# Rests of the edges' first-layer rows in PSUM, their second part on ScalarE, bucket one-hots compared in PSUM

### Which function is being tuned?

```python
x_p, x_f = x[past], x[future]
flow_fwd = concatenate([x_f, x_p, edge_attr], axis=1)
flow_bwd = concatenate([x_p, x_f, edge_attr], axis=1)
h = relu(concatenate([flow_fwd, flow_bwd], axis=0) @ Wf1 + bf1)      # 2 x 103125 rows of 64
flow_total = segment_sum(h @ Wf2 + bf2, concatenate([future, past]), num_segments=3125)
x = layernorm(x + mlp(flow_total))
...
msgs = x[src]                                                         # second layer
neigh_mean = segment_sum(msgs, dst) / maximum(segment_sum(1, dst), 1)
x = layernorm(x + relu(concatenate([x, neigh_mean]) @ W + b))
```

### What was edited?

The rest (ReLU less its first part) overwrites its PSUM bank instead of going to an SBUF tile; ScalarE makes the second part from it, after the copy of `A`; VectorE makes the third part from PSUM and `hid2`. TensorE takes a bank of `pre` again when the third part of its former tile is made. In the prologue, VectorE compares the turned buckets where TensorE left them in PSUM, and ScalarE copies them to SBUF after that.

```diff
-    hid_rest = sb("hid_rest", [P, UNITS, 2, HID])
...
+    s_hid2 = sem("second_parts_made")
...
 
         def turned_buckets(q):
             w = BLOCKS[q][1]
-            act.wait_ge(s_bkT, q + 1)
+            act.wait_ge(s_bhot, q + 1)
             if q >= 2:
                 act.wait_ge(s_pl, q - 1)
             nc.scalar.activation(bucketT[:, q % 2, 0:w], ps_small[:, TURN:TURN + w], ACT.Copy).then_inc(s_bkTc, 1)
...
             nc.scalar.activation(hid1[:, k % 3, 0:n, :, 0:HID],
                                  ps_pre[k % 2][:, 0:n * P].rearrange("p (c h f) -> p c h f", h=2, f=HID), ACT.Relu).then_inc(s_hid1, 1)
 
+        def second_part(k):
+            n = len(cells(k))
+            act.wait_ge(s_rest, k + 1)
+            nc.scalar.activation(hid2[:, k % 3, 0:n, :, :], ps_pre[k % 2][:, 0:n * P].rearrange("p (c h f) -> p c h f", h=2, f=HID),
+                                 ACT.Copy).then_inc(s_hid2, 1)
+
         def copy_A(k):
             s, j0, nj = TILES[k]
             w = a_width(s)
...
             if 1 <= k <= NT:
                 first_part(k - 1)
                 copy_A(k - 1)
+                second_part(k - 1)
 
         for q, (j0, nj) in enumerate(CHUNKS):
             w = nj * P
...
 
         def bucket_hots(q):
             j0, w = BLOCKS[q]
-            dve.wait_ge(s_bkTc, q + 1)
+            dve.wait_ge(s_bkT, q + 1)
             v.tensor_tensor(bhot[:, q % 2, 0:NB * w].rearrange("c (b j) -> c b j", b=NB),
-                            bucketT[:, q % 2, 0:w].rearrange("c (a j) -> c a j", a=1).to_broadcast([P, NB, w]),
+                            ps_small[:, TURN:TURN + w].rearrange("c (a j) -> c a j", a=1).to_broadcast([P, NB, w]),
                             bucket_no[:, 0:NB].rearrange("c (b a) -> c b a", a=1).to_broadcast([P, NB, w]), ALU.is_equal).then_inc(s_bhot, 1)
 
         def bases(q):
...
         def rest_of(k):
             n = len(cells(k))
             dve.wait_ge(s_hid1, k + 1)
-            if k:
-                dve.wait_ge(s_hid3, k)
-            v.scalar_tensor_tensor(hid_rest[:, 0:n, :, :], ps_pre[k % 2][:, 0:n * P].rearrange("p (c h f) -> p c h f", h=2, f=HID), 0.0,
-                                   hid1[:, k % 3, 0:n, :, 0:HID], ALU.max, ALU.subtract).then_inc(s_rest, 1)
-
-        def second_part(k):
+            made = ps_pre[k % 2][:, 0:n * P].rearrange("p (c h f) -> p c h f", h=2, f=HID)
+            v.scalar_tensor_tensor(made, made, 0.0, hid1[:, k % 3, 0:n, :, 0:HID], ALU.max, ALU.subtract).then_inc(s_rest, 1)
+
+        def third_part(k):
             n = len(cells(k))
-            dve.wait_ge(s_rest, k + 1)
-            if k >= 3:
-                dve.wait_ge(s_dst, k - 2)
-            mark(v.tensor_copy(hid2[:, k % 3, 0:n, :, :], hid_rest[:, 0:n, :, :]))
-            return chain[0]
-
-        def third_part(k, after):
-            n = len(cells(k))
-            dve.wait_ge(s_chain, after)
-            v.tensor_tensor(hid3[:, k % 3, 0:n, :, :], hid_rest[:, 0:n, :, :], hid2[:, k % 3, 0:n, :, :], ALU.subtract).then_inc(s_hid3, 1)
+            dve.wait_ge(s_hid2, k + 1)
+            v.tensor_tensor(hid3[:, k % 3, 0:n, :, :], ps_pre[k % 2][:, 0:n * P].rearrange("p (c h f) -> p c h f", h=2, f=HID), hid2[:, k % 3, 0:n, :, :], ALU.subtract).then_inc(s_hid3, 1)
 
         def add_src(k):
             s, j0, nj = TILES[k]
...
                 rest_of(k - 1)
             if k + 2 < NT:
                 hots(k + 2, 1)
-            if 1 <= k <= NT:
-                after = second_part(k - 1)
             if 2 <= k <= NT + 1:
                 add_src(k - 2)
             if 1 <= k <= NT:
-                third_part(k - 1, after)
+                third_part(k - 1)
 
 
         dve.wait_ge(s_acc, NT)
...
             w = BLOCKS[q][1]
             pe.wait_ge(s_home, min(2, q + 1))
             pe.wait_ge(s_bkTc, q + 1)
+            pe.wait_ge(s_bhot, q + 1)
             home_b = home_b0[:, :] if q == 0 else home_bn[:, q - 1, :]
             nc.tensor.matmul(ps_small[0:NB, FIRST:FIRST + w], home_b, ident[0:w, 0:w], start=True, stop=True)
-            pe.wait_ge(s_bhot, q + 1)
             for j in range(NB):
                 last = nc.tensor.matmul(ps_small[0:NB, COUNT:COUNT + w], strip[:, NB - 1 - j:2 * NB - 1 - j], bhot[:, q % 2, j * w:(j + 1) * w],
                                         start=j == 0, stop=j == NB - 1)
...
             n = len(cells(k))
             pe.wait_ge(s_rowTc, k + 1)
             if k >= 2:
-                pe.wait_ge(s_rest, k - 1)
+                pe.wait_ge(s_hid3, k - 1)
             for c, (h, i, jb, j) in enumerate(cells(k)):
                 to = ps_pre[k % 2][:, c * P:(c + 1) * P]
                 for t in range(PARTS):
...
             if n >= 2:
                 pe.wait_ge(s_neic, n - 1)
             else:
-                pe.wait_ge(s_rest, NT)
+                pe.wait_ge(s_hid3, NT)
             for j in range(NB):
                 if n == 0 and j in [a for a, c in LN1]:
                     pe.wait_ge(s_xp, [a for a, c in LN1].index(j) + 1)
```

### What did one profiled run look like?

How to read it: one execution, slowest core, us unless ns; L and a number is a source line. 1 busy time by engine, 2 the same in 40 slices (tenths; PEclk the granted TensorE clock), 3 DMA queues, 4 the chain that set the end, 5 groups by cost and what they waited for, 6 DMA issues and landing times.

```text
span 1273.1 us, 45100 instructions
## 1 busy us (share of the span) xinstructions
PE 1026.3 (81%) x18475; PEld 965.8 (76%) x18475; DVE 968.2 (76%) x3462; ACT 574.4 (45%) x1030; POOL 831.0 (65%) x817
## 2 busy tenths in 40 slices
PE   4585619997868987888679877999988998988896
PEld 3473419997868977888679877999988998986555
DVE  7688868977766886697568667988998987886614
ACT  2540005564534544555346544665655665664110
POOL 2777777777777777777777777777777777400000
PEclk9556659998988998899789988999999999999597
DMA  5371012203211321322033103231211111102270
GB/s 207 105 268 30 21 28 76 67 20 96 71 36 49 82 52 35 81 61 62 14 83 79 42 15 88 65 79 47 48 37 37 36 23 40 26 14 116 123 238 16
DMA packets 129229, 86.28 MB, mean 68 GB/s; under 512 B 57108, under 2 KB 126203, under 8 KB 128632
## 3 DMA queue, kind: packets, MB, share of 16 engines
q1 hardware_dynamic: 101916, 69.51, 18.6%
q0 software_dynamic: 25792, 13.26, 4.6%
q10 hardware_dynamic: 1308, 0.55, 0.2%
HBM read 39.42 MB, written 43.82 MB: 65 GB/s over the span
## 4 chain that ended last, share of the span: by engine, by line
POOL 62%; issue 20%; PE 12%; DVE 4%; DMA 1%; ACT 1%; POOLq 0%; DVEq 0%; SPq 0%; ACTq 0%
POOL placed L556 62%; PE bank L1356 3%; PE bank L1257 1%; PE bank L1261 1%; PE bank L1259 1%; PE bank L1340 1%; PE bank L1331 1%; PE bank L1286 1%; PE bank L1238 1%; PE bank L1292 1%; DVE hot L953 1%; DMA place_list<-place_i 0%; PE bank L1400 0%; PE bank L1270 0%; ACT hid L657 0%
## 5 line engine op out<-in xcount | busy, mean ns | idle before, releaser
L556 POOL DMA_INDIRECT placed<-rows,places x797 | 817.0, 1025 | 260.8 <-issue 242.5
L953 DVE TENSOR_SCALAR hot<-number,tile 128x128 bf16<-128x128 uint16 x1800 | 352.5, 271 | 41.5 <-DMA tile<-placed 41.5
L647 ACT ACTIVATE hotT<-bank 128x1024 bf16<-128x1024 bf16 (+2 forms) x229 | 231.5, 1011 | 265.7 <-PE bank L1238 262.7
L1257 PE MATMUL bank<-V,hotT 128*128 128x128 bf16 x2700 | 305.4, 223 | 0.0
L1259 PE MATMUL bank<-U,hotT 128*128 128x128 bf16 x2700 | 304.1, 222 | 0.0
L1261 PE MATMUL bank<-Cw,rowT 128*128 128x128 bf16 x2700 | 303.1, 222 | 0.0
L962 DVE SCALAR_TENSOR_TENSOR hid_rest<-bank,hid 128x512 f32<-128x512 f32 (+2 forms) x229 | 155.7, 680 | 109.2 <-ACT hid L657 103.6
L657 ACT ACTIVATE hid<-bank 128x512 bf16<-128x512 f32 (+2 forms) x229 | 136.0, 594 | 224.9 <-PE bank L1261 212.5
L1286 PE MATMUL bank<-hid,hot 128*128 128x64 bf16 (+1 forms) x2700 | 121.1, 195 | 123.0 <-DVE hid L976 108.9
L1286 PEld LDWEIGHTS bank<-hid,hot 128*128 128x128 bf16 x2700 | 99.9, 99 | 128.3 <-DVE hid L976 113.3
L1257 PEld LDWEIGHTS bank<-V,hotT 128*128 128x128 bf16 x2700 | 195.1, 100 | 0.3
(11 more groups left out here) (210 smaller groups left out, 979.4 us busy)
## 6 DMA issues: line engine op xcount, KB each, us to landing
blocks_out<-A SPq DMA_DIRECT2D x30, 490.0 KB
A<-blocks_out SPq DMA_DIRECT2D x6, 2450.0 KB, 14.8
placed<-fill SPq DMA_DIRECT2D x9, 1600.0 KB, 12.8
tile<-placed SPq DMA_DIRECT2D x222, 64.0 KB
placed<-rows,places POOLq DMA_INDIRECT x797
ea_in<-in_edge_attr_dram SPq DMA_DIRECT2D x19, 184.0 KB
ea_in<-in_edge_attr_dram SPq DMA_DIRECT2D x11, 176.0 KB
ea_in<-in_edge_attr_dram SPq DMA_DIRECT2D x3, 192.0 KB
```

The source lines that it names most:

```text
L556: pool.indirect_dma_start(out=placed, in_=rows[:, m % RR, c, :], in_offset=None, out_offset=bass.IndirectOffsetOnAxis(ap=index, axis=0)).t ...
L647: nc.scalar.activation(hotT[:, k % 2, 0:2 * n * P], ps_hotT[k % 2][:, 0:2 * n * P], ACT.Copy).then_inc(s_hotTc, 1)
L953: ins = v.tensor_scalar(hot[:, k % RH, side, c, :], number[:, at:at + P], who, None, ALU.is_equal)
L1257: nc.tensor.matmul(to, hotT[:, k % 2, c * P:(c + 1) * P], V[:, j, t, :], start=c == 0 and t == 0, stop=False)
```

### How fast was the old version?

| what | value |
|---|---|
| time, median of 3 runs | 1274.64 us (1272.3 to 1276.39) |
| the profiled execution's own time, and its span | 1276.09 us, 1273.1 us |
| busy: TensorE, VectorE, ScalarE, GpSimd | 1026.3, 968.2, 574.4, 831.0 us |
| chain of waits, by engine | GpSimd 62%, issue 20%, TensorE 12%, VectorE 4% |
| L556, scatters of GpSimd: records, busy, mean | 797, 817.0 us, 1025 ns |
| an L556 scatter with nothing beside it, and the gap before the next | 0.96 us, 0.30 us |
| VectorE waits for a tile of scattered rows, 200 to 400, 400 to 600, 600 to 800, 800 to 1062 us | 7.1, 12.9, 14.5, 0 us |
| VectorE per tile of 4 cells: L962 rest, L970 cast, L976 third part | 689, 440, 693 ns |

### Faster or slower?

Run time went down by 3.3%.

The time fell from 1274.36 to 1231.71 us (medians of 4 runs each): the ratio is 0.9673, 95% interval 0.9661 to 0.9685. The profiled execution has a span of 1228.5 us, 44.6 us less than before.

A forecast was written before the change was run, and what follows sets the result against it. It took GpSimd's series of 806 scatters to bound the kernel up to about 1057 us. Gains of 13 + 14 + 3 = 30 us gave 1244 us, between 1228 and 1261, with chance 0.88 of faster.

The forecast's parts named there:

- The holds: Scatters starting beside VectorE's bucket comparison, cast or subtraction end about 0.85 us after it; the change should remove these holds.
- The bucket term: Early in the kernel, five long scatters of 3.14 to 4.27 us give back about 13 us.
- The steady term: From 200 us to the last wait for scattered rows before 800 us, shorter scatters gain 0.7 x 20 = 14 us.
- What follows the last wait: Behind the last wait before 800 us, tiles run at TensorE's 3.5 us pace; lighter VectorE gains about 3 us.
- The way to the other side: ScalarE waits for the rest, costing 0.1 us more on 229 tiles, GpSimd winning nothing: about 1297 us; chance of slower 0.06.

### Why was the prediction right?

**The main cause.** The kernel got 42.6 us faster mainly because VectorE no longer holds back GpSimd's scatters. In the kernel before, the scatters lasted 55.8 us longer than 806 undisturbed ones of 0.957 us, and after 7.8 us. GpSimd issued them with only 0.30 us between, and VectorE can start a group of tiles only when the group's scattered rows are back. Its wait that ended at 765.8 us before ended at 731.3 us after, 34.5 us earlier, and a later one, of 4.7 us at 1062 us, is gone. These are 39 us of the 44.6 us by which the profiled span fell; the other 5.5 us are the tiles' own faster pace, with the cast off VectorE.

**The holds: right, and shown.** I had read off that a scatter which starts beside the bucket comparison, the cast or the subtraction ends about 0.85 us after that instruction, and took this for a path that VectorE holds while it works in SBUF alone. With nothing but the bucket comparison moved to PSUM, at the same 3.47 us, the kernel took 1259.6 us instead of 1273.7 us, and the excess fell to 38.3 us. With the rest in PSUM too and the cast left on VectorE, at 680 instead of 440 ns on a tile of 4 cells, the excess was 6.3 us and the kernel took 1246.1 us, although VectorE had more to do than before. With the cast on ScalarE but the rest in SBUF, the subtraction alone brought the excess to 29.5 us and the kernel to 1247.9 us. So it is where the operands lie, and neither the work taken off VectorE nor the length of its instructions. What the path is cannot be seen in a trace.

The Trainium skill bears on it: "SBUF — State Buffer", section "SBUF: two separate sides", says that VectorE and GpSimd share a pair of SBUF ports, that a VectorE instruction in a two-port mode, such as a float32 copy within SBUF, has it for its whole length, and that GpSimd then cannot write the descriptors of its DMAs; a VectorE instruction with two SBUF inputs is named there only against a GpSimd instruction that reads SBUF. The trace agrees on the cast: 94 of the long scatters before ended a fixed time after the float32 cast within SBUF. Another 65 ended so after instructions with two SBUF inputs.

**The bucket term: right.** A gain of 13 us was forecast from five long scatters; their excess was 13.4 us, and that part alone gave 14.1 us (1273.66 - 1259.57).

**The steady term: too small, from a wrong share.** For the time from 200 us to the last wait before 800 us I forecast 14 us: 20 us of excess, of which I gave 70% to cast and subtraction and the rest to the one-hot comparisons, which stay. The excess there was 22.5 us, and 19.9 us of it were cast and subtraction. The wait that ended at 765.8 us ended at 749.4 us with the buckets alone and at 731.3 us with the whole change, so the steady part gave 18 us. What I had given to the one-hots was mostly the cast again: long scatters that started beside the one-hots ended 0.12 us after the cast that followed these, 32 of them with 5.9 us in the kernel before. With the buckets alone in PSUM there were 25 with 4.6 us. With the cast moved to PSUM or to ScalarE this group was gone, although all 1800 comparisons are still there with 270 ns each.

**What follows the last wait: too small, and a second wait overlooked.** Behind the wait at 765.8 us I forecast 3 us, from a lighter VectorE alone; it was about 10 us. I had treated that wait as the last one, and the wait at 1062 us showed that GpSimd still set the pace there: it was 4.7 us of the 10. The other 5.5 us are VectorE's lighter work. Up to the tile of that second wait, and without it, the kernel before needed 291.5 us and the one after 286.0 us; with the cast on ScalarE but the rest in SBUF it was 285.9 us, and with the cast left on VectorE, from PSUM, 296.2 us. TensorE was busy for 367 us in either kernel from the wait at 765.8 us, or 731.3 us, to the end of the tiles; its idle time before the sums, ended by the third part, fell from 21.2 to 12.2 us. The forecast of 1244 us was 12 us too high, nearly all of it by this term and the one before, 7 us and 4 us.

**The way to the other side: not taken.** I feared that ScalarE, waiting in order for the rest, would start the next one-hot copy 0.5 us late. It does: the copy starts 0.48 us after the matmuls that it waits for, in the median, and 0.04 us after them before. But ScalarE had 0.82 us of idle time before the first part, in the median, and this absorbs it: 0.38 us are left, and the tiles still follow each other every 3.5 us.

### What carries over to other kernels?

Where GpSimd issues DMAs without a pause and these set the pace, look at VectorE instructions with all their inputs in SBUF that overlap the DMAs' starts: one operand in PSUM freed GpSimd here at no cost to a subtraction, and even where it made a cast half as long again. Count the records beyond the undisturbed length and match their ends with VectorE's. Look for every fixed distance between the two, and not only for the instruction beside which a DMA starts: here one distance was 0.83 us and another 0.12 us, and with the first alone the second group went to the wrong instruction. The sum is what the stage can win, and it reaches the end only up to the last wait for GpSimd that matters. Look for the wait behind that one as well: a lighter engine is worth nothing ahead of a wait that something else ends.

### What did the runs show of the hardware?

A scatter that started beside a cast, a subtraction or a comparison with all inputs in SBUF ended 0.82 to 0.86 us after that instruction, whatever its length (0.44, 0.69 or 3.47 us). So this hold sits about 0.12 us into the 0.957 us of a scatter. The float32 cast within SBUF held scatters at a second point: in the kernel before, all 43 that started 0.45 to 0.65 us before it ended 0.12 us after it. The subtraction with two SBUF inputs showed no such second point: with the rest in SBUF and no cast on VectorE, none of 17 scatters that started 0.45 to 0.65 us before it ended 0.12 us after it. With the cast reading PSUM neither point showed a hold: none of 93 scatters that started beside it was more than 0.03 us too long, and none of 32 that started 0.45 to 0.65 us before it.

The same subtraction that held 60 scatters for 11.2 us in one kernel held 69 for 23.9 us in another: how the two engines fall into step mattered by a factor of two.

The cast of 512 float32 values took 440 ns from SBUF and 680 ns from PSUM; the subtraction took 681 to 693 ns from either. The Trainium skill, "VectorE: DVE Perf Modes", section "Why PSUM operands drop a tier", has the fast float32 copy for SBUF operands only; these numbers agree.
